# A third chunk buffer for edges and a third bank for their transposes

**Profile.** The page is one execution under the profiler, slowest core; times in us unless marked ns, Lnnn a source line. Parts: engine busy times, 40 slices in busy tenths (PEclk is TensorE's granted clock), DMA queues, the critical chain, the costliest instruction groups (busy, mean ns, idle before and its releaser), DMA issues.

```text
span 239.4 us, 10416 instructions; the slowest of 8 cores (228.8 to 239.4 us)
## 1 busy us (share of the span) xinstructions
PE 195.1 (82%) x4574; PEld 185.5 (78%) x4574; DVE 209.6 (88%) x230; ACT 203.8 (85%) x349; POOL 200.2 (84%) x298
## 2 busy tenths in 40 slices
PE   6999988977886886598769758998599479999930
PEld 5599768977885886598769658998499479999930
DVE  1479779999999999999999986999689478999975
ACT  2279999999999999999999999999999999902040
POOL 3489969999999999999999998099979999995000
PEclk9988885788888888768888886888779889999995
DMA  5999999700199179600995980069605970000101
GB/s 129 278 312 221 83 89 86 64 3 3 12 71 80 23 51 76 56 5 7 73 73 44 104 63 5 5 48 73 63 3 43 74 67 3 5 3 11 41 4 44
DMA packets 7101, 14.95 MB, mean 62 GB/s; under 512 B 400, under 2 KB 1808, under 8 KB 7056
## 3 DMA queue, kind: packets, MB, share of 16 engines
q0 software_dynamic: 4752, 8.39, 45.5%
q1 hardware_dynamic: 2304, 5.90, 8.3%
HBM read 38.93 MB, written 0.52 MB: 165 GB/s over the span
## 4 chain that ended last, share of the span: by engine, by line
PE 44%; DVE 26%; issue 24%; DMA 2%; ACT 0%; SPq 0%; DVEq 0%
PE psum L940 31%; DVE shared L655 10%; PE psum L858 7%; DVE G L733 5%; DVE G L728 5%; PE psum L874 4%; PE psum L849 3%; DMA own_xT_sb<-own_xT 2%; DVE kept L647 2%; DVE psum L720 1%; DVE sum_F L745 1%; DVE psum L705 0%; DVE stats L755 0%; DVE y L822 0%; DVE sum_G L811 0%
## 5 line engine op out<-in xcount | busy, mean ns | idle before, releaser
L507 ACT ACTIVATE kept<-s_rows,d_steep 128x512 uint8<-128x512 f32 x259 | 160.3, 738 | 0.0
L375 POOL TENSOR_SCALAR kept<-s_rows,d_steep 128x512 uint8<-128x512 f32 x189 | 127.3, 687 | 0.1
L940 PE MATMUL psum<-G,kept 128*128 128x66 f16 x2048 | 76.8, 202 | 18.6 <-issue 11.5
L940 PEld LDWEIGHTS psum<-G,kept 128*128 128x128 fp8e4 x2048 | 72.8, 103 | 20.1 <-issue 20.1
L647 DVE TENSOR_TENSOR kept<-psum,kept 128x2048 int32<-128x2048 int32 (+1 forms) x33 | 73.2, 2219 | 8.4 <-PE psum L874 8.4
L940 PE MATMUL psum<-F,shared 128*128 128x66 f16 x2048 | 75.5, 201 | 4.2 <-issue 4.1
L940 PEld LDWEIGHTS psum<-F,shared 128*128 128x128 fp8e4 x2048 | 72.9, 103 | 4.6 <-issue 4.6
L655 DVE TENSOR_TENSOR shared<-kept,psum 128x2048 int32<-128x2048 int32 (+1 forms) x33 | 73.2, 2218 | 0.6
L874 PE MATMUL psum<-identb,edge 128*128 128x128 bf16 x256 | 23.4, 244 | 7.6 <-DVE shared L655 6.7
L429 POOL TENSOR_SCALAR kept<-s_rows,d_steep 128x512 uint8<-128x512 f32 x32 | 21.5, 691 | 6.6 <-DVE s_rows L609 6.6
L874 PEld LDWEIGHTS psum<-identb,edge 128*128 128x128 bf16 x256 | 17.8, 110 | 9.8 <-issue 5.0
(11 more groups left out here) (97 smaller groups left out, 92.1 us busy)
## 6 DMA issues: line engine op xcount, KB each, us to landing
edge<-adj POOLq DMA_DIRECT2D x7, 1024.0 KB, 17.6
shared<-xT SPq DMA_DIRECT2D x7, 512.0 KB, 10.9
edge<-adj POOLq DMA_DIRECT2D x2, 512.0 KB, 16.6
shared<-xT SPq DMA_DIRECT2D x2, 256.0 KB, 5.1
own_xT_sb<-own_xT SPq DMA_DIRECT2D x2, 256.0 KB, 10.0
y<-own_x SPq DMA_DIRECT2D x1, 512.0 KB, 16.9
out<-y SPq DMA_DIRECT2D x1, 256.0 KB, 3.2
out<-y SPq DMA_DIRECT2D x2, 128.0 KB, 1.9
```

The costliest lines, as they stand in the source:

```text
L375: last = nc.gpsimd.tensor_scalar(to, s, 1.0, dd, ALU.mult, ALU.add)
L507: last = nc.scalar.activation(to, s, ACT.Relu, bias=dd)
L940: last = nc.tensor.matmul(acc[n][:, col:col + BC], masks[:, h, u, b * P:(b + 1) * P, e], values[:, q * QB + u * E + e, h].rearrange("p s c ...
```

**Old kernel.**

| what | value |
|---|---|
| time, median of 3 runs | 241.08 us (240.7 to 244.6) |
| the profiled execution: time / span of its slowest core | 241.16 us / 239.4 us |
| spans of the 8 cores | 228.8 to 239.4 us |
| mean granted TensorE clock of the 8 cores | 0.815 to 0.953 |
| busy on the slowest core: PE, DVE, ACT, POOL | 82%, 88%, 85%, 84% |
| chain that ended last: PE, DVE, issue | 44%, 26%, 24% of the span |
| one chunk load of 1024 KB, issue to landing | 17.6 us (median of 7) |

**Task.**

```python
Wh = (h @ W.T).reshape(n, K, OUT_DIM).transpose(1, 0, 2)
score_src = jnp.einsum('knd,kd->kn', Wh, a1)[:, :, None]
score_dst = jnp.einsum('knd,kd->kn', Wh, a2)[:, None, :]
e = jax.nn.leaky_relu(score_src + score_dst, 0.2)
e = jnp.where((adj == 0)[None, :, :], -jnp.inf, e)
alpha = jnp.nan_to_num(jax.nn.softmax(e, axis=-1), nan=0.0)
h_prime = jnp.einsum('kij,kjd->kid', alpha, Wh)
x = _layernorm(x + h_prime.transpose(1, 0, 2).reshape(n, K * OUT_DIM))
```

**Modification.**

`edge` gets a third chunk buffer. To make room, four pieces of prologue data (the core's own transposed x, `src_wide`, `ident` and `ones`) are placed in the memory of that buffer; the first load into it waits until the prologue's last use of them. Still two chunks are loaded at once at the start; the others are issued after other steps than before. From step 16 on the transposed edges rotate over three PSUM banks; the third is the one in which G's units are weighed during the first 15 steps, so the transpose for step 16 waits for the last of these units. At step 14 two sets of transposes are issued (for steps 16 and 17), and from then on those of step k + 3 stand between the matmuls of step k.

```diff
-    NC, NS, NL, NT = 2, 6, 4, 2
+    NC, NS, NL, NT = 3, 6, 4, 2
+    AT_ONCE = 2
-    LOAD_AT = {2: 6, 3: 9, 4: 13, 5: 16, 6: 20, 7: 24}
+    LOAD_AT = {2: 4, 3: 5, 4: 8, 5: 12, 6: 16, 7: 21}
+        early = edge[:, NC - 1].rearrange("p b e -> p (b e)").bitcast(fp32)
-        own_xT_sb = sb("own_xT_sb", [P, OWN], fp32)
+        own_xT_sb = early[:, 0:OWN]
-        src_wide = sb("src_wide", [P, HEADS, P], fp32)
+        src_wide = early[:, OWN:OWN + HEADS * P].rearrange("p (h c) -> p h c", h=HEADS)
-        ident = sb("ident", [P, P], fp32)
-        ones = sb("ones", [P, P], fp32)
+        ident, ones = (early[:, OWN + (HEADS + n) * P:OWN + (HEADS + n + 1) * P] for n in range(2))
-        edge_bank = [bank(6), bank(7)]
+        edge_bank = [bank(6), bank(7), bank(BANKS)]
+
+        def home(k):
+            return k % NT if k < QUADS else (k - QUADS + NT) % (NT + 1)
+
+        def last_at_home(k):
+            return max([m for m in range(k) if home(m) == home(k)], default=None)
...
                 if c >= NC:
                     pool.wait_ge(transposed, (c - NC + 1) * CQ)
+                elif c == NC - 1:
+                    pool.wait_ge(s_own_psum, 1)
...
-            for c in range(1, NC):
+            for c in range(1, AT_ONCE):
                 load_edges(c)
...
-                nc.vector.tensor_tensor(at, edgeT[k % NT][:, heads, words], at, ALU.bitwise_and).then_inc(step_set, 1)
+                nc.vector.tensor_tensor(at, edgeT[home(k)][:, heads, words], at, ALU.bitwise_and).then_inc(step_set, 1)
...
-                if k >= NT:
-                    pe.wait_ge(rest_set, k - NT + 1)
+                held = last_at_home(k)
+                if held is not None:
+                    pe.wait_ge(rest_set, held + 1)
+                elif k >= NT:
+                    pe.wait_ge(G1_set, UNITS)
...
-                    if k + NT < STEPS:
+                    if k < QUADS - 1:
                         transpose_edges(k + NT)
+                    if QUADS - 2 <= k < STEPS - NT - 1:
+                        transpose_edges(k + NT + 1)
```

More of the change, by code:

```diff
@@ L612, in tile_steps @@
                 return sum(dve_tiles(m) > 0 for m in range(k + 1))
-            early = [(k, tile) for k in range(len(FIRST_OWN)) for tile in tiles(k)[2]]
+            early_tiles = [(k, tile) for k in range(len(FIRST_OWN)) for tile in tiles(k)[2]]
             def early_tile():
-                k, (h, u, e) = early.pop(0)
+                k, (h, u, e) = early_tiles.pop(0)
                 dve.wait_ge(rows_set[1], HEADS // 2)
@@ L622, in early_tile @@
                 last = nc.vector.tensor_scalar(to, row_bank[h], dd, 0.0, ALU.add, ALU.max)
-                if not early or early[0][0] > k:
+                if not early_tiles or early_tiles[0][0] > k:
                     last.then_inc(own_compared, 1)
@@ L634, in own_tiles @@
                     to, s, dd = compare_operands(k, h, u, e)
-                    last = nc.vector.scalar_tensor_tensor(to, s, dd, edgeT_u8[k % NT][:, u, :, e], ALU.add, ALU.min)
+                    last = nc.vector.scalar_tensor_tensor(to, s, dd, edgeT_u8[home(k)][:, u, :, e], ALU.add, ALU.min)
                 last.then_inc(own_compared, 1)
@@ L654, in take_rest @@
                 heads, words = words_of(parts(k)[n])
-                nc.vector.tensor_tensor(rest[:, k % NL, heads, words], kept[:, k % NS, heads, words], edgeT[k % NT][:, heads, words],
+                nc.vector.tensor_tensor(rest[:, k % NL, heads, words], kept[:, k % NS, heads, words], edgeT[home(k)][:, heads, words],
                                         ALU.bitwise_xor).then_inc(rest_set, 1)
@@ L873, in transpose_edges @@
                     for b in range(IB):
-                        last = nc.tensor.transpose(edgeT16[k % NT][:, (u * IB + b) * P:(u * IB + b + 1) * P],
+                        last = nc.tensor.transpose(edgeT16[home(k)][:, (u * IB + b) * P:(u * IB + b + 1) * P],
                                                    edge16[:, c % NC, b, at:at + P], identb[:, :])
```

**Outcome.** Run time went down by 2.7%.

The changed kernel takes 234.5 us (median of 4 runs, 233.44 to 235.12) where the kernel before takes 241.01 us beside it: a ratio of 0.9729, 95% interval 0.9675 to 0.9784. That is 6.5 us less. In some executions the cores of one die run at a lower granted clock and the kernel takes longer; the ratios leave these out, the medians do not.

What follows compares the result with a forecast made beforehand. The prediction took VectorE and TensorE together to set the end of the second half. It took 4.2 us of standstills and 2 us of the rest: 241 - 6 = 235 us, range 230.5 to 240.5.

Steps and rivals of the forecast that it cites:

- 4.2 us of standstills: Second half, TensorE: pauses of 3.01 and 1.23 us inside runs of matmuls leave this half, counted as 4.2 us won.
- 2 us from the third bank and the clock: Second half: the rest of the gain, 2 us, beyond the standstills; VectorE could lose 8.4 us of waits, TensorE gives less.
- The last load moves to near 160 us: GpSimd's last chunk load starts after step 21 instead of 24, near 160 us; before, it started at 179.44 us.
- The standstills move into the first half and cost little there: TensorE's pauses of 3.01 and 1.23 us move to the first half, where VectorE has more per step and TensorE slack.
- The third bank lets VectorE run on: Second half: transposes one step further ahead, so a TensorE standstill of about 3 us no longer stops VectorE at once.
- Without pauses eight more steps may run at the lower clock: TensorE, second half: 4.85 us a step at the lower clock against 4.31 at full clock; eight steps lose 4 us.
- GpSimd's waits of 6.08 and 1.38 us cost nothing: Second half, GpSimd: the third chunk buffer drops these two waits, with no gain in time from that itself.
- Loads of chunks 2 and 3 back to back, or the wait for the last weighed unit, hold up the start: Slower case: GpSimd and TensorE's start, or the first group's end, delayed 3 us in all: 244 us; no separate chance given.
- TensorE's instructions arriving late beside the load: Second half: reading of TensorE's five stops inside matmul runs, where no semaphore is awaited, while a chunk load is under way.

**Why the prediction was right, and which of its terms was not.**

The main cause: the last chunk load now starts at 155.6 us instead of 179.4 us, so one load fewer runs while TensorE's stream sets the end. TensorE stands still in the middle of runs of matmuls while a chunk load is under way, each time because its next block of instructions came late (the trace shows the block's packet, below), and behind 146 us these standstills fell from 7.9 us to 3.0 us on the slowest core. With the third buffer and the earlier loads alone the kernel took 235.63 us, beside 241.52 us of the kernel before (ratio 0.9718) and a ratio of 0.9729 for the whole change. With buffer and bank kept and only the old load steps put back it took 243.04 us. With the last two loads left out of the kernel before, TensorE's part of the second group took 73.6 us on every core, against 76.9 to 83.7 us with them.

Point by point:

- *Predicted 235 us, 6 us won.* Measured 234.5 us, 6.5 us won. The total held; of its two terms, 4.2 us of standstills and 2 us from the third bank and the clock, the second did not. That the sum still came out is in part luck: 0.7 us more of standstills and 1.6 us of a slow stretch stand where the 2 us were put.
- *The last load moves to near 160 us and 4.2 us of standstills (3.01 + 1.23) leave the second half.* It starts at 155.59 us, and 4.94 us left between the slowest cores. Right in mechanism, and near in size. With the last two transfers left out of the kernel before, six of eight cores had no standstill behind 146 us and the time fell to 233.88 us, which shows that the loads cause them.
- *The standstills move into the first half and cost little there.* Only part of them moved: in the mean of the eight cores they fell from 6.5 to 2.6 us behind 146 us and rose from 7.3 to 8.4 us between 40 and 146 us. They did not delay the second group: its first matmuls begin at 143.4 to 145.3 us on the eight cores, against 142.0 to 146.6 us before. Core 4 of the changed kernel stood still for 14.0 us there, the most of the eight, and its span is 229.8 us, in their middle.
- *The third bank lets VectorE run on, and with the clock this gives about 2 us more.* This step failed. VectorE does run on: its waits went from 8.4 us to none. But the bank alone gave 241.23 us (ratio 0.9929 to 1.0006), and without it the gain was whole although VectorE waited 1.9 to 5.8 us a core. I took VectorE and TensorE to set the end together, and VectorE's waits for a cost beside TensorE's standstills; they were the same loss seen from the engine that follows. TensorE's step of 4.85 us, or 4.31 us at full clock, already came one after the other with no wait for VectorE, and nothing that VectorE did earlier could shorten it.
- *Without pauses eight more steps may run at the lower clock (0.81) and lose 4 us.* This did not come. The granted clock was 0.81 from 148 us up to the standstill before 170.68 us in the changed kernel, 0.57 for 4.4 us behind it, and 0.98 to 1.00 from then on; the kernel before went the same way around its standstill before 172.47 us. What the clock did give is the slow stretch behind a standstill: 1.6 us went with the standstill of 3.01 us.
- *GpSimd's waits of 6.08 and 1.38 us cost nothing.* With buffer and bank in place, those waits gone and the old load steps put back, the kernel was not faster but 0.4% slower.
- *Loads of chunks 2 and 3 back to back, or the wait for the last weighed unit, hold up the start (244 us).* The wait exists (1.8 us on TensorE), but the second group's first matmuls begin at 145.22 us, against 145.86 us before.

The prediction read the standstills as TensorE's instructions arriving late beside the load. Their positions and the packets of the trace bear this out. TensorE's matmuls in the timeline of the kernel before:

```profile
163.79 0.30 PE L874 MATMUL psum<-identb,edge 128*128 128x128 bf16 x2
...
164.90 0.57 PE L874 MATMUL psum<-identb,edge 128*128 128x128 bf16 x6 [0.82 <-issue]
...
165.30 2.34 PE L940 MATMUL psum<-F,shared 128*128 128x66 f16 x64
...
167.47 2.13 PE L940 MATMUL psum<-G,kept 128*128 128x66 f16 x58
...
172.47 0.43 PE L940 MATMUL psum<-G,kept 128*128 128x66 f16 x6 [2.87 <-issue]
```

Between two standstills lie 6 + 64 + 58 = 128 matmuls with their 128 weight loads. The page lists 36 packets with 0.59 MB on the instruction queue, 16 KB each, and 9,148 instructions of TensorE over 36 is 254. In the changed kernel eight transposes more stand ahead, and the standstill comes eight matmuls sooner in its run, after 50 instead of 58. So these stops lie 256 instructions apart, the size of such a block.

The DMA queues of the kernel before, from 186 to 190 us beside the load and from 200 to 226 us without one (packets, MB, share of 16 engines), show the blocks themselves:

```profile
q0 software_dynamic: 130, 0.27, 96.5%
q8 instruction: 1, 0.02, 1.5%
...
q8 instruction: 7, 0.11, 1.8%
```

The one packet of the first stretch ran from 187.04 to 187.97 us, 8.66 us after the start of the packet ahead of it; TensorE had stopped at 186.38 us and went on at 189.39 us, 1.4 us after the packet landed. Without a load the packets come about 4.0 us apart. In the traces of the two kernels and of the four experiments, each of the 126 standstills that end behind 146 us, on whatever core, ends 0.8 to 1.6 us after such a packet landed. So a standstill is the wait for a block of 256 instructions that comes late beside a chunk load; why the packet starts late there is not shown.

The Trainium skill, page "Runtime: NRT & Kernel Launch", section "Instruction fetch mechanics", says that a sequencer refills its instructions in 16 KiB blocks of 256 through a DMA queue of its own, and that the cost of crossing a boundary is "mostly hidden". The packets and the spacing agree. The cost agrees where no load is under way (no standstill behind 197 us on the core shown) and does not beside one, where a crossing took up to 3.55 us.

**What to carry to other kernels.**

When an engine stops in the middle of a run that waits for nothing, look at what the DMA queues do then, the instruction queue too; a load that no engine waits for as data can still hold up the engine with the longest program (here TensorE, 9,148 of 10,416 instructions). Place such loads where that engine has slack, and judge a gain by the engine on the chain: waits of an engine that follows are the same loss counted again. If two changes come together, run each alone before giving either credit.

**What the runs showed of the hardware.**

- TensorE's instructions came in packets of 16 KB, about 4.0 us apart without a load; beside a load of 1 MB the packet that ended a standstill of 3.01 us started 8.66 us after the one ahead of it. Single standstills went to 3.55 us on the slowest core of the kernel before and to 4.0 us on core 6, with loads that took 17.6 us to land (median); with the last two loads left out no core had one behind 148 us.
- On the slowest core of the kernel before, a standstill of 3.01 us was followed by 4.8 us at a mean granted clock of 0.64, which made it half as dear again (4.6 us in all). Not every standstill of that length was: behind 2.81 us on core 5 of the changed kernel, and 3.34, 3.34 and 3.07 us on three cores of the kernel before with the third bank alone, the clock did not fall.
- On the slowest core of either kernel TensorE ran mostly at a granted clock of 0.81 up to about 170 us and mostly at 1.00 from about 176 us on. The Trainium skill, page "TensorE: Matmul & The Clock Gate", section "Part 1: The HAM clock gate", tells of a peak-current limit that holds a whole die's clock at 13/16 (81.2%) once three of its cores run dense matmuls. The 0.81 agrees with it; cores 6 and 7 of the kernel before do not, with a mean of 0.97 from 60 to 120 us where cores 4 and 5 of the same die had 0.79. What ended the 0.81 is not shown; it was not the standstill, since with the last two loads left out of the kernel before all eight cores went from 0.81 to 1.00 between 174 and 176 us, with no standstill behind 148 us.
